# Both attention layers with all 37 steps written out in the program in place of a loop over the middle ones

### What does this kernel compute?

```python
# block 0: rope, causal softmax, 16 heads of 8
h = layernorm(x) * (1 + ca) + sa
q, k, v = heads(h @ Wq.T + bq), heads(h @ Wk.T + bk), heads(h @ Wv.T + bv)
dots = einsum('bnih,bnjh->bnij', rope(q) * scale, rope(k))
o = einsum('bnij,bnjh->bnih', softmax(where(mask, -1e5, dots)), v)
x = x + ga * (o @ Wo.T + bo)
x = x + gb * moe_top2_gelu(layernorm(x) * (1 + cb) + sb)      # 8 experts, 128 -> 512 -> 128
# block 1: differential attention, 32 score maps of head size 4, no mask
h = layernorm(x) * (1 + ca) + sa
aw = softmax(q1 k1) - lam * softmax(q2 k2)
x = x + ga * (rmsnorm(aw @ v) * subln_w * (1 - LAMBDA_INIT)) @ Wo.T
x = x + gb * moe_top1_capacity(layernorm(x) * (1 + cb) + sb)  # 8 experts, 128 -> 128 -> 128
```

### Which lines change?

The loop over steps 6 to 26 is gone, on all five engines and in both attentions; all 37 steps are written out with a constant i. In a written-out step, the function `wait` gives a constant value to the semaphore wait. In the loop it gave a value worked out from the register, and where `own` was given, the engine executed a further increment of a semaphore of its own behind the wait.

```diff
-        loop_first, loop_steps = 6, (NB - 9) // 3 * 3
...
         def steps(eng, step):
 
-            for i in range(-2, loop_first):
-                step(i, i % 3)
-            with eng.Fori(loop_first, loop_first + loop_steps - 2, 3) as i:
-                for r in range(3):
-                    step(i + r, (loop_first + r) % 3)
-            for i in range(loop_first + loop_steps, NB + 3):
+            for i in range(-2, NB + 3):
                 step(i, i % 3)
```

### What does the profiler show before the change?

The page is one execution under the profiler, slowest core; times in us unless marked ns, Lnnn a source line. Parts: engine busy times, 40 slices in busy tenths (PEclk is TensorE's granted clock), DMA queues, the critical chain, the costliest instruction groups (busy, mean ns, idle before and its releaser), DMA issues.

```text
span 2562.4 us, 60447 instructions
## 1 busy us (share of the span) xinstructions
PE 1972.9 (77%) x16313; PEld 1273.8 (50%) x16391; DVE 1711.6 (67%) x4514; ACT 1358.8 (53%) x2969; POOL 1316.8 (51%) x1808
## 2 busy tenths in 40 slices
PE   2677777777777749998498888888888888888454
PEld 1455555545455539998144444444444444444232
DVE  3577676666777532221589988889889898998222
ACT  1354444444444524443177766677667776777411
POOL 1145454545545431111337766766667666765645
PEclk7899898888889869999599999999999999999766
DMA  6122222222222123343222222222122222221143
GB/s 187 49 70 84 61 81 59 70 72 62 80 62 81 46 72 124 121 126 92 55 56 72 77 65 66 76 75 73 56 81 72 64 73 69 70 67 44 51 139 114
DMA packets 172289, 199.50 MB, mean 78 GB/s; under 512 B 32158, under 2 KB 135918, under 8 KB 172016
## 3 DMA queue, kind: packets, MB, share of 16 engines
q1 hardware_dynamic: 157680, 165.87, 23.1%
q0 software_dynamic: 14336, 30.50, 3.9%
HBM read 120.11 MB, written 79.27 MB: 78 GB/s over the span
## 4 chain that ended last, share of the span: by engine, by line
PE 37%; DVE 17%; issue 15%; DMA 12%; POOL 8%; SPq 5%; ACT 5%; DVEq 1%; POOLq 0%; ACTq 0%
PE OB L861 6%; DVE MX L1351 6%; PE AB L822 5%; PE CS L844 5%; PE CS L1033 5%; PE AB L1021 4%; DMA max_dram<-MTS 3%; DMA parts_dram<-PARTS 3%; DMA QS<-max_dram 2%; SPq L486 2%; PE MI L885 2%; PE AB L826 2%; DVE KM L1333 2%; POOL QK L1644 2%; SPq L481 1%
## 5 line engine op out<-in xcount | busy, mean ns | idle before, releaser
L1351 DVE TENSOR_REDUCE MX<-AB 128x2 f32<-128x512 f32 (+1 forms) x1408 | 925.1, 681 | 242.6 <-PE AB L822 119.5
L708 ACT ACTIVATE PT<-CS 128x512 f32<-128x512 f32 x1408 | 759.8, 602 | 184.9 <-PE CS L844 149.1
L844 PE MATMUL CS<-QS,KM 128*128 128x256 bf16 (+1 forms) x3072 | 538.5, 270 | 8.9 <-issue 3.7
L822 PE MATMUL AB<-KM,QS 96*128 96x512 bf16 x1024 | 397.5, 404 | 54.4 <-DVE MX L1351 24.6
L861 PE MATMUL OB<-PT,VB 128*32 128x256 f32 (+1 forms) x6144 | 385.8, 369 | 6.6 <-ACT PT L708 0.4
L844 PEld LDWEIGHTS CS<-QS,KM 128*128 128x128 bf16 x3072 | 282.1, 102 | 172.9 <-ACT PT L708 33.8
L861 PEld LDWEIGHTS OB<-PT,VB 128*32 128x32 f32 x6144 | 162.6, 109 | 150.9 <-issue 76.7
L822 PEld LDWEIGHTS AB<-KM,QS 96*128 96x128 bf16 x1024 | 102.0, 100 | 192.0 <-DVE MX L1351 120.2
L1654 POOL TENSOR_TENSOR RMS<-RMS,NHALF 128x32 f32<-128x32 f32 x32 | 174.4, 5450 | 4.8 <-POOL RMS L1652 3.9
L1709 POOL DMA_INDIRECT xs<-H,SIDX x128 | 135.4, 1058 | 75.4 <-issue 38.2
L1722 POOL DMA_INDIRECT GY<-ys,GIS x128 | 140.3, 1096 | 59.0 <-issue 30.0
(11 more groups left out here) (265 smaller groups left out, 3679.4 us busy)
## 6 DMA issues: line engine op xcount, KB each, us to landing
parts_dram<-PARTS SPq DMA_DIRECT2D x192, 128.0 KB
QS<-parts_dram SPq DMA_DIRECT2D x384, 64.0 KB
MB<-mod_dram SPq DMA_DIRECT2D x64, 320.0 KB, 3.4
xs<-KM SPq DMA_DIRECT2D x32, 385.0 KB, 3.2
KU<-parts_dram SPq DMA_DIRECT2D x64, 192.0 KB
KM<-xs SPq DMA_DIRECT2D x71, 128.0 KB, 2.1
ys<-OT SPq DMA_DIRECT2D x71, 128.0 KB, 1.7
KU<-parts_dram SPq DMA_DIRECT2D x64, 128.0 KB
```

Source lines behind the costliest of these rows:

```text
L708: nc.scalar.activation(PT[:, (2 * G + kb) % 4, g0 * w:g1 * w], CS[n % 3][:, :], ACT.Exp).then_inc(e_exp.sem, 1)
L822: mm(bank[:, :].rearrange("p (j t) -> p j t", j=2), QS[0:ROWS, o, c, q * P:q * P + P], KM[0:ROWS, o, j:j + 2, c, :], start=True, stop=True ...
L844: x = mm(CS[n % 3][:, g * w:g * w + w], KM[:, o, j, c, kb * P:kb * P + P], QS[:, o, c, T - w:T], start=(g == 0), stop=bool(L), skip_group_ ...
L1351: v.tensor_reduce(dst, src, AX.X, ALU.max).then_inc(e_amax.sem, 1)
```

### How long did it take before?

| what | value |
|---|---|
| median of 3 runs | 2561.69 us (2560.03 to 2568.23) |
| the profiled execution's own time, and its span | 2564.21 us, 2562.4 us |
| PE, DVE busy | 1972.9 us (77%), 1711.6 us (67%) |
| ACT, POOL busy | 1358.8 us (53%), 1316.8 us (51%) |
| instructions in the span | 60447 |
| instruction queues q8 and q14 | 1.79 MB and 1.34 MB, 0.3% and 0.2% of 16 engines' span |
| chain that ended last | PE 37%, DVE 17%, issue 15%, DMA 12%, POOL 8%, SPq 5%, ACT 5% |

### What was predicted before the run?

It took the chain of waits between engines to bound each step; gains of 37 to 57 us (first attention) and 30 to 38 us (second), 67 to 95 us together, taken as 81, gave 2561.7 - 81, about 2481 us, range 2455 to 2510.

### What happened to the run time?

Change in run time: -3.0%.

The changed kernel takes 2486.27 us, median of 4 runs (2482.36 to 2489.09), against 2562.03 us for the kernel before, a ratio of 0.9699 with a 95% interval of 0.9678 to 0.9721: 76 us less. The profiled execution has a span of 2480.4 us. All ratios are of fast executions; one slow execution among the ten with TensorE alone written out (3045 us) and one among the thirteen of the kernel before beside the first four experiments (10276 us) count in the medians alone.

What follows compares the result with a forecast made beforehand.

Steps and rivals of the forecast that it cites:

- The written-out steps beside the loop are the yardstick: Both attentions: written out, looped steps should be like those beside the loop, gaining 67 to 95 us together.
- the first term: First attention: 21 looped steps gain 1.75 to 2.71 us each, 37 to 57 us.
- In the second attention the loss sits where the loop turns back: Second attention: stores 39.16 us apart across a turn's end, 34.40 us inside; gain 30 us, or up to 38 us.
- What an engine spends between instructions lies on the chain: Both attentions' steps: waits from engine to engine bound a step, including time between instructions; no separate size given.
- The low clock follows from the pauses and goes with them: Loops of both attentions: granted clock 0.89 against 0.97 and 0.93, and 0.96 against 1.00, would recover without pauses.
- The way to the other side, that a longer program must be fetched and stalls in every step: Both attentions: 4.76 us stalls in 42 steps, not 14, cost 133 us; kernel near 2668 us; chance of slower 0.05.

Runs made afterwards that it cites:

- the first four experiments: One turn of 21 steps, TensorE alone written out, all but TensorE written out, and increments put back, sharing runs of the kernel before (median 2567.92 us).
- another program without loops: Against the kernel before, one turn of 21 steps in place of seven of three, which came out with constants like the changed kernel: 2488.95 us, 0.9706.

### Why was the prediction right?

It forecast 2481 us (2455 to 2510) and the kernel took 2486 us, against 2562 us before. The gain has two main causes. In the second attention 27 of 34.2 us lay in the six steps in which the loop turned back, where the engines paused and TensorE then ran at a low clock. In the first attention most of the 46.4 us came from slower hops between instructions in every looped step: the loop's extra semaphore increments, put back alone into the written-out steps, cost 27.2 us. Point by point:

- **The written-out steps beside the loop are the yardstick.** The prediction compared the 21 looped steps of each attention with the few that were written out in the kernel before, and expected 37 to 57 us from the first attention and 30 to 38 us from the second. The same steps measured 46.4 us (550.64 to 504.20) and 34.2 us (760.79 to 726.62). The sum held because little else moved: these two make 80.6 us of the 82.0 us between the profiled spans, and the stretches around them moved by +2.0, -4.6 and +1.1 us. That the first term came out at the middle of its range is partly luck: another program without loops took 508.74 us for the same steps.
- **In the second attention the loss sits where the loop turns back.** Right, and this is the main cause there. The six steps with a turn in them took 39.13 us on the mean, the 15 others 35.07 us, and a written-out step 34.60 us. At each turn the engines pause for 2.2 to 3.3 us, in a loop whose instructions the queues fetch anew in every turn, and then TensorE runs for 3 to 6 us at a granted clock near 0.5. With three turns in place of seven on VectorE, GpSimd and SyncE alone (TensorE and ScalarE written out) the loss of these steps fell from 24.0 to 12.9 us. The prediction didn't say that the pauses of the engines overlap. They do: with TensorE's loop alone these steps lost 22.2 us, with only the other four engines' loops 27.0 us, with all 34.2 us, and with TensorE alone written out the whole took 2566 us and gained nothing.
- **What an engine spends between instructions lies on the chain.** Right, but too vague for the first attention, where it is the main cause. With every step written out and only the loop's extra semaphore increments put back, its 21 steps took 531.4 us, 27.2 us more than without them (22.7 us more than another program without loops, timed on the same chip). From VectorE's result to SyncE's store of it a hop took 0.10 us with the increment and 0.02 us without; on GpSimd, which executes two thirds of the increments, two instructions that hang on one another stood 0.18 us apart and 0.09 us without. The other 19 us were not parted by a run of their own. Some 10 us go with the turns, by the store starts of the kernel before (27.39 us for a step with a turn, 25.75 us for another); for the rest the register operations that work out a wait's value are the likely part, since the same hop took 0.28 us with two of them in it. TensorE's loop cost nothing there: with all engines but TensorE written out the steps took 504.3 us, as in the changed kernel. Its instruction queue moved 4 packets in that loop, all in the first turn, so that it wasn't fetched anew, and a step with a turn took 24.04 us, another 24.00 us.
- **The low clock follows from the pauses and goes with them.** Right for the second attention: a clock of 0.50 stands behind the pause at each of the six turns in the kernel before and again with TensorE's loop alone, and the stretch went from 0.96 to 1.00. In the first attention no engine has such a pause in the kernel before, and yet the clock was 0.89 there, 0.93 written out and 0.90 with the increments alone put back: there it went with the slower steps, and which of the two led the other isn't shown.
- **The way to the other side, that a longer program must be fetched and stalls in every step.** It didn't come. The two instruction queues moved 3.13 MB with the loops and 2.89 MB with all steps written out, since the second attention's loop fetched its code in every turn: 1.68 MB against 1.10 MB for the same 21 steps. The Trainium skill, Runtime: NRT & Kernel Launch (Instruction fetch mechanics), says that a taken branch whose target isn't in the current window of two pages forces a fetch before the engine goes on, while the next page of straight code is fetched during the current one. The traces of the second attention agree: 2.93 us idle on TensorE at a turn, none at that place written out. In the first attention they don't, as to the two pages, 16 KiB each in that section: TensorE's loop there, some 73 KB a turn by a seventh of its 0.51 MB written out (an estimate), was not fetched again after the first turn. The section gives TensorE 128 KiB of instruction memory, which would hold that.
- **The five microseconds that are missing** are within what single executions differ by: the profiled execution of the changed kernel was the fastest of its four (2482 to 2489 us), so that the profiled spans differ by 82.0 us and the medians by 75.8 us.

### What carries over to other kernels?

When a kernel has both looped and written-out steps of the same kind, measure one against the other before changing anything: their difference, times the looped steps, was the result here within 6 us. Then ask what goes with the turn and what goes with the step: a turn costs most where the body is fetched again (see whether the instruction queue is busy in the loop), and all engines have to be freed of it together, since their pauses overlap: writing out TensorE alone gained nothing (2566 us, against 2568 us beside it). In a chain of short hops between engines, a wait that rides on the working instruction (0.02 us from the result to the next issue here) is cheaper than one that needs an increment (0.10 us) or an increment and register operations (0.28 us) of its own.

### What did the runs show of the hardware that I had not expected?

- A loop can move more instruction bytes than the same steps written out: 1.68 MB against 1.10 MB in the second attention. Whether it does depends on the body: TensorE's loop of the first attention moved 0.07 MB in 21 steps (0.51 MB written out), that of the second 1.00 MB (0.75 MB written out).
- Fewer turns needn't fetch less: in the second attention queue q14 moved 0.49 MB with seven turns of three steps on VectorE, GpSimd and SyncE, and 0.61 MB with three turns of six, which took 11.1 us less. The time went with the number of turns, not with the bytes.
- The pauses of 2.63 us on TensorE, 2.23 us on ScalarE and 2.98 us on VectorE were each seen without any releaser at a turn of the second attention's loop; TensorE's loop of the first attention turned back without one of over 1 us. The Trainium skill, Advanced Engine Details and Errata (Control Flow Timing), gives about 51 ns for a branch and 108 ns for a compare with branch. No row here shows the branch alone.
- Some 17 to 28 ns of semaphore increment on SyncE, harmless by its length, made a hop longer by 0.08 us, and the increments of all engines together made the kernel longer by 27.7 us (2516.65 against 2488.95 us for the program without loops on the same chip).
